# Matmul operands of 48 and 6 rows padded to 128x128, and rebuilt engine orders, in a GRU and graph-attention kernel

### What is the reference?

```python
# layer 0, three times: m = h @ weight[i]; aggr = A^T @ m; h = gru(aggr, h)
# layer 1
h = (x @ proj_kernel + proj_bias).reshape(b, n, H, C_HEAD)
lf = einsum('bnhc,hc->bnh', h, attn_fst); ls = einsum('bnhc,hc->bnh', h, attn_snd)
logit = leaky_relu(lf[:, :, None, :] + ls[:, None, :, :])
attn = softmax(where(G == 1, logit, NEG_INF), axis=2)
out = einsum('bijh,bjhc->bihc', attn, h)
# layers 2 and 3: one head, W and a in place of the projection; layer 2 takes its softmax along the other axis
x = layernorm(x + out)
```

### What does the change do?

The parts, the rows and the selectors become tiles of 128 partitions and 128 columns for all layers; what is not part of the 48 or 6 is zero. `parts` and `parts2` become one tile, cleared by GpSimd at the start; `sel16` and `sel2` are cleared by VectorE at the start. R transposes 128x128, ScalarE copies 128 partitions, and X multiplies with 128 rows. `b_wide` moves into the memory of `probT[1]`. In the scheduler the durations of TensorE's tasks and of some of GpSimd's are other numbers, and the lean of an item may differ by layer (the values given are those of before). Hunks with further durations of the same kind are left out.

```diff
@@ -106,9 +106,9 @@
 IDENT_READY = 1600
-SEED, SHAKE = 545, 0
-
-LEAN = [266837, 6451, 31895, 25523, 12278, 7484, 89381, 11169, 6555]
+
+LEAN = [[266837, 266837, 266837], [6451, 6451, 6451], [31895, 31895, 31895], [25523, 25523, 25523], [12278, 12278, 12278], [7484, 7484, 7484], [89381, 89381, 89381], [11169, 11169, 11169], [6555, 6555, 6555]]
+PAIR_LEAN = [0, 0, 0, 0, 0, 0, 0, 0]
 LOADS = (["wT_0", "wih_0", "wih_1", "wih_2", "xT_0", "vectors", "whh_0", "whh_1", "whh_2", "x_0", "adj_0", "xT_1", "x_1", "adj_1", "wT_1", "wT_2", "bias1"]
...
@@ -154,7 +154,7 @@
-    task("dve", ("consts",), 1900)
+    task("dve", ("consts",), 4300)
     task("dve", ("biases",), 400, loaded("vectors"), of("dve", "consts", lag=0))
...
@@ -183,7 +183,7 @@
         else:
-            task("pool", ("xsplit", p), 3156, *deps, of("pool", "xsplit", p - 1, lag=0) if p > NS else (None, 0))
+            task("pool", ("xsplit", p), 2050, *deps, of("pool", "xsplit", p - 1, lag=0) if p > NS else (None, 0))
         task("dve", ("edges", p), 202, loaded(f"adj_{p}"), *([of("pe", "agg", SLOT[p - NR, LAYERS - 1])] if p >= NR else []),
...
@@ -221,13 +221,13 @@
                     deps += [of("dve", "whh", gate)]
-                task("pe", ("gates_h", g, c, gate), 654, *deps)
+                task("pe", ("gates_h", g, c, gate), 708, *deps)
                 deps = [of("dve", "agg", g), of("pe", "gates_h", g, c, GATES - 1, lag=0), of("dve", "panel", GATES * it + gate)]
...
                     deps += [of("pe", "gates_u", g, 0, GATES - 1, lag=0)]
-                task("pe", ("gates_u", g, c, gate), 654, *deps)
+                task("pe", ("gates_u", g, c, gate), 708, *deps)
             last = [of("dve", "gru", g - 1, c), of("act", "gru", g - 1, c, lag=0)] if g else []
...
@@ -235,9 +235,9 @@
             if it < LAYERS - 1:
-                task("pool", ("split", g, c), 1764, of("dve", "gru", g, c), of("pe", "gates_h", g, KC - 1, GATES - 1),
+                task("pool", ("split", g, c), 1250, of("dve", "gru", g, c), of("pe", "gates_h", g, KC - 1, GATES - 1),
                      *([of("pool", "split", g, 0, lag=0)] * c))
-        task("pe", ("turn", g), 427, *[of("dve", "gru", g, c) for c in range(KC)], *node_free("turn", g))
+        task("pe", ("turn", g), 436, *[of("dve", "gru", g, c) for c in range(KC)], *node_free("turn", g))
         if it < LAYERS - 1:
...
@@ -290,8 +290,8 @@
                 deps += [att("dve", (2, "X", 0), 2)]
-            spent = {"T": cost(0, 214), "P": 696, "R": cost(54, 55), "X": 707 if layer == 1 else cost(54, 167),
-                     "Y": 427 if layer == 1 else cost(0, 107), "A": 1640 if layer == 1 else cost(0, 427)}[kind]
+            spent = {"T": cost(0, 218), "P": 748 if layer == 1 else 718, "R": cost(20, 56), "X": 690 if layer == 1 else cost(20, 168),
+                     "Y": 436 if layer == 1 else cost(0, 109), "A": 1792 if layer == 1 else cost(0, 432)}[kind]
             task("pe", part, spent, *deps)
...
@@ -363,14 +363,20 @@
-def draws(seed):
-
-    while True:
-        seed = (seed * 1103515245 + 12345) % (1 << 31)
-        yield seed / (1 << 31)
-
-
-def make_schedule(seed=SEED, shake=SHAKE):
+def leaning(part):
+
+    what, *arg = part
+    if what == "att":
+        q, j = arg[0], arg[1]
+        return LEAN[q][CONTENT[ITEMS[q][2]][j][0] - 1]
+    if what in ("norm0", "apply0"):
+        return LEAN[arg[0]][0]
+    if what in ("agg", "gates_h", "gates_u", "gru", "split", "turn"):
+        return PAIR_LEAN[SLOTS[arg[0]][0]]
+    return 0
+
+
+def make_schedule():
...
@@ -385,10 +391,10 @@
     assert len(sorted_) == len(T)
-    level, draw = {}, draws(seed)
+    level = {}
     for t in reversed(sorted_):
         level[t] = T[t][0] + max([lag + level[u] for u, lag in followers[t]], default=0)
-    urgency = {t: level[t] + shake * next(draw) + (LEAN[t[1][1]] if t[1][0] in ("att", "norm0", "apply0") else 0) for t in T}
+    urgency = {t: level[t] + leaning(t[1]) for t in T}
     done, free, ready = {}, {e: 0 for e in ENGINES}, {e: {} for e in ENGINES}
...
@@ -458,13 +464,12 @@
         a_cols = {m + 1: a.rearrange("p (c w) -> p c w", c=KC) for m, a in enumerate(a_sides)}
-        b_wide = sb("b_wide", [P, KC, P])
         ident = sb("ident", [P, P])
...
         pick2 = sb("pick2", [6, 2])
-        sel16 = sb("sel16", [6 * H, 2 * H, P], BF16)
-        sel2 = sb("sel2", [6, 2, P], BF16)
+        sel16 = sb("sel16", [P, 2 * H, P], BF16)
+        sel2 = sb("sel2", [P, 2, P], BF16)
         minus_half = sb("minus_half", [P, GS])
...
@@ -504,13 +509,12 @@
         xT_hi, xT_lo = (per_stream_late(n, lambda n: [P, KC, n * P], F32R) for n in ("xT_hi", "xT_lo"))
+        b_wide = probT[1][:, 0:KC, :]
         below, result = (per_stream_late(n, lambda n: [P, n, D]) for n in ("below", "result"))
...
         terms, rest = (per_stream(n, lambda n: [P, n, 2 * H]) for n in ("terms", "rest"))
-        parts = per_stream("parts", lambda n: [P, n, 3, 2 * H], BF16)
-        parts2 = per_stream("parts2", lambda n: [P, n, 3, 2], BF16)
-        rows = per_stream("rows", lambda n: [6 * H, n, P], BF16)
+        parts, rows = (per_stream(name, lambda n: [P, n, P], BF16) for name in ("parts", "rows"))
         mtop = [[sb(f"mtop_{s}_{i}", [P, HU]) for i in range(2)] for s in range(NSTR)]
...
@@ -668,6 +672,8 @@
             settle(pool.memset(minus_half[:], -0.5))
+            for s in range(NSTR):
+                settle(pool.memset(parts[s][:], 0.0))
...
@@ -725,7 +731,7 @@
                 src = terms[s][:, 0:n, :] if layer == 1 else h2[s][:, 0:n, D:L2C]
-                to = (parts[s] if layer == 1 else parts2[s])[:, 0:n]
+                to = parts[s][:, 0:n, 0:3 * w].rearrange("p n (a b) -> p n a b", a=3)
                 left = rest[s][:, 0:n, 0:w]
...
@@ -921,11 +927,9 @@
                     pe.wait_ge(parts_ready[s], nth(q, layer - 1, each=3))
-                    w = 6 * H if layer == 1 else 6
-                    src = parts[s] if layer == 1 else parts2[s]
-                    o = bank[0:w, 0:GS * P // 2].bitcast(BF16).rearrange("r (g i) -> r g i", g=GS)
+                    o = bank[:, 0:GS * P // 2].bitcast(BF16).rearrange("r (g i) -> r g i", g=GS)
                     for k in range(n):
-                        last = pe.transpose(o[:, k, :], src[:, k].rearrange("p a b -> p (a b)"), ident_b[:])
+                        last = pe.transpose(o[:, k, :], parts[s][:, k, :], ident_b[:])
                     return last
...
@@ -933,7 +937,7 @@
                     k, half = divmod(u, 2)
-                    row = rows[s][0:6 * H, k, :]
+                    row = rows[s][:, k, :]
...
@@ -947,7 +951,7 @@
                         o = bank[:, k * P:(k + 1) * P]
-                        row = rows[s][0:6, k, :]
+                        row = rows[s][:, k, :]
                         if layer == 2:
...
@@ -1045,8 +1049,7 @@
                 if kind == "R":
-                    w = 6 * H if layer == 1 else 6
-                    act.activation(flat(rows[s][0:w, 0:n, :]), bank[0:w, 0:n * P // 2].bitcast(BF16), ACT.Copy).then_inc(drained(q, j)[0], 1)
+                    act.activation(flat(rows[s][:, 0:n, :]), bank[:, 0:n * P // 2].bitcast(BF16), ACT.Copy).then_inc(drained(q, j)[0], 1)
                 if kind == "X" and phase == 0:
...
@@ -1104,13 +1107,15 @@
                 dve.wait_ge(ident_ready, 1)
+                dve.memset(sel16[:], 0.0)
+                dve.memset(sel2[:], 0.0)
                 dve.tensor_copy(ident_b[:], ident[:])
...
                 settle(dve.tensor_tensor(pick2[:], pick2[:], ident[0:6, 4:6], ALU.add))
-                dve.tensor_copy(sel16[:], pick16[:].unsqueeze(2).to_broadcast([6 * H, 2 * H, P]))
-                dve.tensor_copy(sel2[:], pick2[:].unsqueeze(2).to_broadcast([6, 2, P])).then_inc(consts_done, 1)
+                dve.tensor_copy(sel16[0:6 * H], pick16[:].unsqueeze(2).to_broadcast([6 * H, 2 * H, P]))
+                dve.tensor_copy(sel2[0:6], pick2[:].unsqueeze(2).to_broadcast([6, 2, P])).then_inc(consts_done, 1)
...
@@ -1128,7 +1133,7 @@
                 dve.wait_ge(weight_in["bias1"], 16)
-                dve.tensor_copy(b_wide[:], b_col[:].unsqueeze(2).to_broadcast([P, KC, P])).then_inc(bias_done, 1)
+                dve.tensor_copy(b_wide, b_col[:].unsqueeze(2).to_broadcast([P, KC, P])).then_inc(bias_done, 1)
```

More of the change, by code:

```diff
@@ L205, in tasks @@
             deps += [loaded(f"x_{p}"), of("dve", "edges", p)]
-        task("pe", ("agg", g), 872, *deps)
+        task("pe", ("agg", g), 892, *deps)
         task("act", ("agg", g), 478, of("pe", "agg", g))
@@ L251, in tasks @@
         more = POOL_APPLY * (n - 1)
-        task("pool", ("norm0", q), 1122 + more, of("dve", "norm0", q))
+        task("pool", ("norm0", q), 1350 + more, of("dve", "norm0", q))
         task("act", ("apply0", q), 493, of("pool", "norm0", q, lag=LAT - more))
@@ L328, in tasks @@
                 if u == n - 1:
-                    task("pool", part, 1122 + more, me("dve"))
+                    task("pool", part, 1350 + more, me("dve"))
```

(4 more changed lines are left out.)

### Where does the old version spend its time?

How to read it: one execution, slowest core, us unless ns; L and a number is a source line. 1 busy time by engine, 2 the same in 40 slices (tenths; PEclk the granted TensorE clock), 3 DMA queues, 4 the chain that set the end, 5 groups by cost and what they waited for, 6 DMA issues and landing times.

```text
span 447.3 us, 9148 instructions; the slowest of 8 cores (444.4 to 447.3 us)
## 1 busy us (share of the span) xinstructions
PE 434.0 (97%) x3414; PEld 397.0 (89%) x3414; DVE 282.0 (63%) x696; ACT 262.5 (59%) x664; POOL 181.3 (41%) x425
## 2 busy tenths in 40 slices
PE   7999999999999999999999999999999999999993
PEld 6999999998899899889899999999998878887772
DVE  3694354665675566677744657655347598757874
ACT  2454353435866655655865655555445898777683
POOL 3053333533025464644332453365342204335655
PEclk9999999999999999999999999999999999899998
DMA  7930000210000000310000000000000000000002
GB/s 203 286 114 0 2 1 1 60 60 0 2 1 1 2 0 1 82 61 26 1 1 1 1 1 2 0 25 25 2 1 2 1 0 1 2 0 1 2 17 79
DMA packets 7243, 12.00 MB, mean 27 GB/s; under 512 B 928, under 2 KB 2336, under 8 KB 7200
## 3 DMA queue, kind: packets, MB, share of 16 engines
q1 hardware_dynamic: 7200, 11.42, 8.7%
HBM read 9.32 MB, written 2.10 MB: 26 GB/s over the span
## 4 chain that ended last, share of the span: by engine, by line
PE 83%; DVE 6%; POOL 4%; ACT 3%; DMA 2%; issue 2%; SPq 0%; POOLq 0%; DVEq 0%
PE gates_rz L759 10%; PE gates_rz L761 10%; PE gates_rz L760 10%; PE gates_ih L759 5%; PE gates_ih L761 5%; PE gates_ih L760 5%; PE node_bank L828 4%; PE att_bank L973 4%; PE att_bank L777 4%; PE att_bank L984 3%; PE att_bank L966 3%; PE att_bank L759 2%; PE node_bank L880 2%; PE att_bank L761 2%; PE att_bank L760 2%; PE att_bank L911 2%
## 5 line engine op out<-in xcount | busy, mean ns | idle before, releaser
L689 POOL TENSOR_TENSOR dd<-h_feat,nn 128x256 f32<-128x256 f32 x48 | 36.2, 756 | 101.4 <-ACT nn L1031 101.1
L759 PE MATMUL gates_rz<-h_hi,whh_hi 128*128 128x256 f32 x192 | 57.6, 300 | 0.3 <-DVE whh_lo L1136 0.2
L759 PE MATMUL gates_rz<-u_hi,wc_hi 128*128 128x256 f32 x192 | 57.1, 298 | 0.4 <-DVE u_lo L1184 0.4
L1020 ACT ACTIVATE tr<-gates_rz,half_b 128x256 f32<-128x256 f32 x48 | 22.7, 473 | 53.3 <-PE gates_ih L761 49.1
L761 PE MATMUL gates_rz<-u_hi,wc_lo 128*128 128x256 f32 x192 | 53.9, 281 | 0.0
L761 PE MATMUL gates_rz<-h_hi,whh_lo 128*128 128x256 f32 x192 | 53.8, 280 | 0.0
L760 PE MATMUL gates_rz<-u_lo,wc_hi 128*128 128x256 f32 x192 | 53.8, 280 | 0.0
L760 PE MATMUL gates_rz<-h_lo,whh_hi 128*128 128x256 f32 x192 | 53.8, 280 | 0.0
L1189 DVE SCALAR_TENSOR_TENSOR pre<-tr,hn 128x256 f32<-128x256 f32 x48 | 21.3, 443 | 43.9 <-ACT hn L1021 43.7
L1060 ACT ACTIVATE prob<-prob,mtop 128x128 f32<-128x128 f32 x128 | 40.3, 393 | 7.9 <-DVE mtop L1259 7.8
L759 PEld LDWEIGHTS gates_rz<-h_hi,whh_hi 128*128 128x128 f32 x192 | 36.2, 189 | 1.4 <-issue 0.6
(11 more groups left out here) (231 smaller groups left out, 1344.9 us busy)
## 6 DMA issues: line engine op xcount, KB each, us to landing
h_feat<-in_xT SPq DMA_DIRECT2D x8, 256.0 KB, 5.0
x_in<-in_x SPq DMA_DIRECT2D x8, 256.0 KB, 6.2
out<-result SPq DMA_DIRECT2D x7, 256.0 KB, 2.0
adj_in<-in_adj SPq DMA_DIRECT2D x8, 128.0 KB, 6.2
prob<-in_p SPq DMA_DIRECT2D x3, 256.0 KB, 11.3
y<-in_wT SPq DMA_DIRECT2D x2, 256.0 KB, 6.5
xn<-in_wih SPq DMA_DIRECT2D x2, 256.0 KB, 5.5
y<-in_whh SPq DMA_DIRECT2D x2, 256.0 KB, 8.0
```

What stands on the lines that cost most here:

```text
L689: pool.tensor_tensor(dd[c][:], h_feat[r][:, c, :], nn[c][:], ALU.subtract).then_inc(d_ready[c], 1)
L759: pe.matmul(o, w_hi, x_hi, start=start, stop=False, skip_group_check=True)
L1020: act.activation(tr[c][:], bank3(gates_rz[c], 2)[:, 0, :], ACT.Tanh, bias=half_b[:, c:c + 1], scale=0.5)
```

### How fast was the old version?

| | |
|---|---|
| median of 3 runs | 448.18 us (448.06 to 450.45) |
| the profiled execution, span of the slowest core | 447.3 us (cores 444.4 to 447.3) |
| PE busy | 434.0 us, 97% |
| DVE, ACT, POOL busy | 282.0, 262.5, 181.3 us |
| PE busy in tenths, 40 slices | 7999999999999999999999999999999999999993 |
| PE clock granted, in tenths | 9999999999999999999999999999999999899998 |

### Did it help?

The edit saved 3.0% of the run time.

The kernel with the change took 436.59 us (median) beside 448.53 us before, a ratio of 0.9701 (95% interval 0.9668 to 0.9733): 3.0% faster. The ratio is taken over the fast runs of both kernels and so differs from the quotient of the medians (0.973); a run of 489.87 us, in which four cores were granted 0.80 to 0.81 of TensorE's clock, is left out. The profiled execution took 436.59 us, its slowest core spans 434.8 us.

A forecast was written before the change was run, and what follows sets the result against it. The prediction took TensorE to bound the kernel, up to about 380 us. It summed 448.2 - 14 (pairs ahead of 380 us) - 1.5 (tail) + 3 (uncovered waits) to 436 us, range 428 to 446.

The forecast's parts named there:

- TensorE bounds the kernel up to about 380 us: Whole kernel up to about 380 us: TensorE issues with hardly a wait; the chain that ended last is 83% PE.
- The price of about 0.2 us for an entry and exit: Around operands of 48 or 6 rows: a shape change costs about 0.1 us each way; for fills of rows an estimate.
- 91 pairs: 32 score fills of the first attention layer, 32 graphs in layers 2 and 3, 27 fills of transposed rows: 18 us.
- The possibility that the gaps come from a change of data type: Part of the slower case: gaps come from the data type and remain in part; about 453 us, slower 0.07 overall.
- 14 us ahead of 380 us: Some 70 pairs lie ahead of 380 us, where TensorE is the limit: 14 us saved.
- 1.5 in the tail: The remaining pairs fall into a tail also waiting for ACT, DVE and POOL: worth 1 to 2 us, 1.5 in the sum.
- 3 given back: Faster TensorE uncovers waits for the eviction and softmax chains: about 3 us lost.
- The memsets at the start are free: Two memsets at the start, about 2 us of DVE, lie in a wait of that engine.
- the strongest way to a slower result: Rebuilt orders place attention fills differently, lengthening the tail behind 380 us by 15 us or more: about 453 us; slower 0.07 overall.

### Why was the prediction right, and where a step of it missed?

**The cause.** What made the kernel faster is that no product's stationary operand is smaller than 128x128 any more, so that TensorE no longer changes between shapes. With the padding alone, all orders left as they were, the kernel took 434.7 us beside 450.3, a ratio of 0.967 and so the whole of the measured 3.0%; with the same operands padded to 64 in place of 128 it took 451.1 us beside 450.3. The zero rows cost nothing that shows: a 512-column product holds the engine for 0.21 to 0.23 us until a product of its own shape, with 128 rows, 64 rows or 48 rows, and only the way into and out of the smaller shape adds 0.1 us each time. Nor is it the clock: cores granted a mean of 0.994 ended at 444.4 to 446.7 us in the kernel before and at 431.2 to 433.6 with the padding alone.

**That TensorE bounds the kernel up to about 380 us, so that time taken from it comes off the end:** right. Its busy time fell by 13.7 us (434.0 to 420.3) and the median by 11.9.

**The price of about 0.2 us for an entry and exit, from three gaps in one timeline, times 91 pairs, 18 us:** right. With the padding alone TensorE's busy time fell by 17.3 us (434.0 to 416.7), 0.19 us for each of the 91. In the time of the kernel a pair shows a little less, as some lie where TensorE waits: padding only the operands of the score products was worth 2.6% (11.5 us), 0.18 us for each of 64 pairs; padding only the transposes of the term parts was worth 0.9% (4.0 us), 0.15 us for each of 27. For these transposes the price had been an estimate carried over from the score products. It held although there the columns of the stationary operand are few (128 rows, 48 or 6 columns) and not the rows: the step into them fell from 0.21 to 0.13 us and the step out of them from 0.23 to 0.12. The possibility that the gaps come from a change of data type is answered too: the step of 0.32 us lay between two bf16 products, and the padding took 0.1 us from it with all types left as they were.

The Trainium skill, "TensorEngine Tiling (Array Packing)", section "Key Properties", says that changing the tiling mode (not merely the tile) drains the engine. The traces agree as far as they go: 0.1 us more at each change between 128 rows and 48, 64 or 6, and no more than 0.02 between two products of 6 rows; that these changes are changes of that mode, no row shows. They also show the weight load of the smaller operand starting with its own product (101.92 us both), and after the padding 0.22 us ahead of it, with the "issue" idle time of that queue falling from 9.0 us in 37 places to 0.6 in 2. The Trainium skill, "TensorE: Matmul & The Clock Gate", section "Step-by-step: what each phase is for", describes weight loads that are pulled ahead of running products, and says that the time of a load goes by the columns and not by the rows. The traces agree on the time of the load itself (92 and 94 ns with 48 rows, 98 with 128, as medians); what the small operand loses is the early start.

**14 us ahead of 380 us and 1.5 in the tail, less 3 given back:** the sum was close, the split too lopsided. On one core (core 5) the last 512-column selector product in the attention banks started at 379.3 us before and at 367.5 with the padding alone, 11.8 us earlier; from there to the end of the span it was 66.7 us and then 63.7, another 3.0.

**About 3 us given back to waits that a faster TensorE uncovers:** borne out by size. The padding alone left the slowest core with 16.9 us in which TensorE had nothing to do, against 13.3 before.

**The memsets at the start are free:** nothing speaks against it. The two on VectorE take 0.91 and 0.17 us, half of the 2 us assumed, and the selectors are done at about 5.4 us, while that engine sat waiting until 9.4 us before.

**The step that missed: the rebuilt orders.** The prediction gave them no term of their own in the sum. It named them only as the strongest way to a slower result, by 15 us of added latency in the tail behind 380 us, for about 453 us. Without the padding they took 461.5 us beside 450.3, 2.6% slower, and the cause is TensorE's clock and not latency. In the profiled run the core granted a mean of 0.954 ended at 459.6 us and the one at 0.987 at 448.0; in two more runs a core at 0.994 ended at 445.0 and 445.6 us, where cores of the kernel before with 0.994 ended at 444.4 to 446.7. At the same clock, then, the orders cost nothing. The low clock of the slowest core lay mostly between 360 and 410 us (a mean of 0.56 up to 380 and of 0.78 behind it), in part ahead of the tail that was named.

With the padding the same orders lose little, if anything: the whole change took 0.970 of the time before and the padding with the old orders 0.967, with intervals that overlap (0.9668 to 0.9733, 0.9640 to 0.9697). What they do lose goes with the clock again. The three cores of the changed kernel with means of 0.985 to 0.987 have spans of 434.4 to 434.8 us, the five with 0.992 to 0.996 end at 430.3 to 432.9, and the slowest core sets the time. From 360 to 380 us the slowest was granted 0.83 and did 141 products, where the core at 0.996 was granted the full clock and did 158. So the gain is the padding's, and the rebuilt orders add nothing that can be measured.

That 436 us was met to within 1 us is in part luck. Taken from the same 448.2 us, the ratio of the padding alone gives 433.4 us, about 2 us below the sum of the prediction, and it takes the lower clock under the rebuilt orders, for which the sum had no term, to come back to 436.6.

Why the clock falls in those orders stays open. It fell after a stretch of 33-column products, but the kernel with the padding and the old orders has such stretches too (from 348.5 and 356.5 us) and kept the full clock from 330 to 380 us. More fill products brought the mean back to 0.975 to 0.990 and made that kernel slower still (466.3 us beside 449.4), because they take TensorE's own time. Why the padding, with the same rebuilt orders, brings the means of the cores from 0.954 to 0.987 up to 0.985 to 0.996 is not shown either.

### What carries over to other kernels?

Look at the distance between starts around every matmul whose operands don't fill 128 rows and 128 columns; if it is larger than between two like products, count the changes of shape, and pad with zeros where the engine is the limit and the smaller products are few and scattered. Pad to the full shape: half of it, 64 in place of 128, gained nothing here (a ratio of 1.002, where 128 gave 0.967). Small products that follow each other pay only once (0.07 us between two of 6 rows, 0.15 back to 128). And when a change comes with new orders or new durations, time each half alone, with the granted clock of every core beside the time, and compare cores that were granted the same clock: here that separated an order that is slow from one that only lost its clock.

### What did the runs show of the hardware that was not expected?

- Products of 64 rows among products of 128 rows pay as much as those of 48 or 6: 0.32 us to the next start where 0.22 is enough. A stationary operand of 48 columns pays about the same, 0.19 us on the engine for the way in and out.
- The same program gets a different clock on each core: with the rebuilt orders and no padding, 0.954 on one core and 0.987 on another core of the same die in the same run, 11.6 us apart at the end.
- Fills that hold the clock can cost more than the clock: 140 more of them raised the lowest mean of the profiled run from 0.954 to 0.975, and the time from 461.5 to 466.3 us. At the same granted clock of 0.987 a core ended at 459.2 us with them and at 448.0 without.
